# Projecting the second batch of a pair during the score rows of the first, in a mixture-of-experts and attention kernel

**Profiler page.** The page is one execution under the profiler, slowest core; times in us unless marked ns, Lnnn a source line. Parts: engine busy times, 40 slices in busy tenths (PEclk is TensorE's granted clock), DMA queues, the critical chain, the costliest instruction groups (busy, mean ns, idle before and its releaser), DMA issues.

```text
span 677.6 us, 14591 instructions
## 1 busy us (share of the span) xinstructions
PE 513.6 (76%) x3817; PEld 458.2 (68%) x3818; DVE 363.7 (54%) x1752; ACT 339.6 (50%) x686; POOL 455.1 (67%) x487
## 2 busy tenths in 40 slices
PE   3405100799969999687884599858999999999696
PEld 2305000799959999555672357646998989998696
DVE  5797710133223555646679835676467453655662
ACT  5123000477746777664553545553755557766400
POOL 2067777777777777677765777773777736777762
PEclk9655555799989999889995889987989999999889
DMA  8999911699958998311111111115877657998794
GB/s 311 369 309 363 409 63 50 217 289 287 287 190 261 290 289 266 124 53 52 56 48 31 41 53 52 55 51 164 280 241 230 210 171 233 286 268 258 221 341 144
DMA packets 80639, 134.07 MB, mean 198 GB/s; under 512 B 12432, under 2 KB 37584, under 8 KB 78544
## 3 DMA queue, kind: packets, MB, share of 16 engines
q1 hardware_dynamic: 64320, 95.70, 43.4%
q0 software_dynamic: 15616, 36.73, 17.2%
q10 hardware_dynamic: 656, 1.08, 0.4%
HBM read 64.26 MB, written 69.21 MB: 197 GB/s over the span
## 4 chain that ended last, share of the span: by engine, by line
PE 40%; POOL 30%; issue 13%; DVE 11%; ACT 4%; DMA 2%; ACTq 0%; DVEq 0%; POOLq 0%
POOL sorted_in L447 18%; POOL yg L463 11%; PE bank L600 9%; PE bank L611 8%; PE bank L587 4%; PE bank L684 4%; PE bank L759 3%; PE bank L736 3%; DVE res L1315 2%; PE bank L749 2%; ACT xln L829 1%; DVE stats L1043 1%; PE bank L525 1%; DVE runs L1134 1%; DVE left L1067 1%
## 5 line engine op out<-in xcount | busy, mean ns | idle before, releaser
L447 POOL DMA_INDIRECT sorted_in<-xln,pos x256 | 250.6, 979 | 126.9 <-issue 77.1
L463 POOL DMA_INDIRECT yg<-sorted_out,pos x192 | 185.4, 966 | 75.3 <-issue 74.2
L1340 DVE COPY wk<-keys_sb 128x128 f32 x512 | 88.1, 250 | 174.0 <-PE bank L600 159.7
L600 PE MATMUL bank<-sxT,wk 128*128 128x128 f32 x1024 | 139.1, 280 | 4.3 <-ACT sxT L899 4.3
L611 PE MATMUL bank<-vals_sb,hT 128*128 x1024 | 136.2, 277 | 0.0
L600 PEld LDWEIGHTS bank<-sxT,wk 128*128 128x128 f32 x1024 | 127.6, 196 | 6.1 <-ACT sxT L899 5.8
L611 PEld LDWEIGHTS bank<-vals_sb,hT 128*128 128x128 f32 x1024 | 125.4, 193 | 0.6 <-issue 0.2
L587 PE MATMUL bank<-ident,xin 128*128 128x128 f32 x512 | 80.5, 283 | 58.0 <-DMA xin<-sorted_in 51.1
L899 ACT COPY sxT<-bank 128x512 f32<-128x512 f32 x128 | 75.4, 590 | 88.7 <-PE bank L587 87.1
L587 PEld LDWEIGHTS bank<-ident,xin 128*128 128x128 f32 x512 | 62.3, 146 | 61.5 <-issue 59.8
L913 ACT COPY yout<-bank 128x512 f32<-128x512 f32 x128 | 75.0, 586 | 46.8 <-PE bank L611 38.1
(11 more groups left out here) (161 smaller groups left out, 579.0 us busy)
## 6 DMA issues: line engine op xcount, KB each, us to landing
xin<-sorted_in SPq DMA_DIRECT2D x128, 256.0 KB
sorted_out<-yout SPq DMA_DIRECT2D x124, 256.0 KB
sorted_in<-work SPq DMA_DIRECT2D x16, 1024.0 KB, 12.4
sorted_in<-xln,pos POOLq DMA_INDIRECT x256, 2.2
yg<-sorted_out,pos POOLq DMA_INDIRECT x192
res<-in_L_attn_x_dram SPq DMA_DIRECT2D x8, 256.0 KB, 6.0
out_dram<-res SPq DMA_DIRECT2D x8, 256.0 KB, 3.5
sorted_out<-yout ACTq DMA_DIRECT2D x4, 256.0 KB
```

Source lines behind the costliest of these rows:

```text
L447: nc.gpsimd.indirect_dma_start(out=Xs[h], out_offset=bass.IndirectOffsetOnAxis(ap=pos[:, t, k:k + 1], axis=0), in_=xln[:, t, :], in_offset ...
L463: nc.gpsimd.indirect_dma_start(out=yg[:, m % YR, k, :], out_offset=None, in_=Ys[h], in_offset=bass.IndirectOffsetOnAxis(ap=pos[:, h * HT + ...
L600: last = nc.tensor.matmul(bank23[:, s, q * P:(q + 1) * P], wk[:, u, q, :], sxT[:, s, q * P:(q + 1) * P], start=True, stop=True)
L1340: last = nc.vector.tensor_copy(wk[:, s, q, :], keys_sb[:, bass.ds(e, 1), :].rearrange("p o d -> p (o d)"))
```

**Timings so far.**

- time, median of 3 runs: 676.88 us (675.98 to 678.42)
- the profiled execution: 679.38 us, its span 677.6 us
- busy: TensorE, VectorE, ScalarE, GpSimd: 513.6 (76%), 363.7 (54%), 339.6 (50%), 455.1 (67%) us
- chain that ended last, by engine: PE 40%, POOL 30%, issue 13%, DVE 11%, ACT 4%, DMA 2%
- chain, its first lines: POOL L447 (scatter) 18%, POOL L463 (gather) 11%, PE L600 9%, PE L611 8%
- granted TensorE clock, mean: 0.872

**Task.**

```python
x = x + 0.5 * _L0_ffn_ref(_layernorm(x), expert_sel, keys, values)    # top-4 of 64 experts, relu, gates
x = x + _L0_attn_ref(_layernorm(x), Wq, bq, Wk, bk, Wv, bv)           # causal, one head, per batch of 1024 rows
x = x + 0.5 * _L0_ffn_ref(_layernorm(x), expert_sel, keys, values)
```

**Change tried.** The attention goes batch by batch. The prelude handles the first two chunks only. The statistics, normalising and shifts of the other two run during the score rows of the first batch; they are turned when tile 6 of that batch is reached and projected around tile 7, into PSUM banks that the scores of the first batch have left. The second batch's score rows start after that. The combinings of gathered tiles are placed anew: those that the second pair's last two chunks need come after its first and second score tiles, and in the first pair one pair of tiles is combined after every third score tile from tile 3 on.

The core of the diff:

```diff
+        def project_place(c):
+            return ((bank67[:, 1, :], bank23[:, 0, :], bank23[:, 1, :]),
+                    (bank45[:, 0, :], bank45[:, 1, :], bank67[:, 0, :]),
+                    (bank67[:, 0, :], bank67[:, 1, :], bank45[:, 0, :]),
+                    (bank45[:, 1, :], bank01[:, 0, :], bank01[:, 1, :]))[c]
...
# TensorE
-                for c in range(2 * BC + 1):
-                    if c < 2 * BC:
-                        turn_chunk(base + c, bank01[:, c % 2, :], pair * HT + c * CH)
-                    if c >= 1:
-                        project(c - 1)
+                for c in range(BC):
+                    turn_row(c)
+                for c in range(BC):
+                    project(c)
...
-                    if j == 0:
-                        pe.wait_ge(q_ready, 2 * BC * (pair + 1))
+                    if i == 0:
+                        pe.wait_ge(q_ready, 2 * BC * pair + (row + 1) * BC)
...
-                    if j + 2 < 2 * BT:
+                    if j % BT + 2 < BT:
                         scores(j + 2)
...
+                    if j == BT - 2:
+                        turn_row(BC)
+                        turn_row(BC + 1)
+                    if j == BT - 1:
+                        project(BC)
+                    if j % BT + 1 < BT:
                         turn_probs(j + 1)
...
                     weigh(j)
+                    if j == BT - 1:
+                        project(BC + 1)
+                        scores(BT)
+                        scores(BT + 1)
+                        turn_probs(BT)
# ScalarE
+                spread_of(1)
+                turned_of(0)
+                rows_of(1)
+                project_out(0)
+                turned_of(1)
+                project_out(1)
...
+                    if j == BT - 2:
+                        turned_of(BC)
+                        turned_of(BC + 1)
+                    if j == BT - 1:
+                        project_out(BC)
+                        project_out(BC + 1)
+                        exps(BT)
+                        exps(BT + 1)
+                        probs_out(BT)
...
+                    if j in (2, 3):
+                        spread_of(BC + j - 2)
+                    if j == 4:
+                        rows_of(BC)
                     for c, part in along.get(j, ()):
                         route_part(HALVES + pair, c, part)
+                    if j == 5:
+                        rows_of(BC + 1)
# VectorE
+                    if r == 1 and g == NG - 1:
+                        shifts(ATT_BASE[0], 0)
...
+                if pair == 0:
+                    attend_spread(pair, 1)
                 else:
...
                     dve.wait_ge(ranks_out, HALVES + pair)
                     slots_of(0, slice(CH, HT))
+                shifts(ATT_BASE[pair] + 1, 1)
+                values_out(0)
+                values_out(1)
+
+                def second_row(j):
+                    if j in (0, 1):
+                        if pair == 1:
+                            combine_next((BC + j + 1) * CH)
+                        elif j == 0:
+                            combine_pair(HT - LAG, HT - LAG)
+                        attend_spread(pair, BC + j)
+                    elif j in (2, 3):
+                        shifts(ATT_BASE[pair] + BC + j - 2, j % 2)
...
+                    if j == BT - 1:
+                        values_out(BC)
                     me.did(nc.vector.reciprocal(rinv[:, j % 2, :], rowsum[:, j % 4, :]))
...
+                    if j == BT - 1:
+                        values_out(BC + 1)
+                        largest(BT)
+                        largest(BT + 1)
+                    second_row(j)
                     between(j)
                     alongside(j)
...
-            attend(0, lambda j: combine_next(min(4 + j // 3 * 2, YR)))
+            attend(0, lambda j: combine_next(j // 3 * 2))
```

More of the change, by code:

```diff
@@ L190, in moe_attention_macaron_kernel, with turn_place @@
         bank67 = pb("bank67", [P, 2, 512])
+        def turn_place(c):
+            return bank01[:, c % 2, :] if c < BC else bank45[:, c % 2, :]
+        def project_place(c):
[3 more added lines that the diff above has]
+                    (bank45[:, 1, :], bank01[:, 0, :], bank01[:, 1, :]))[c]
         def spread_place(t):
@@ L690, in attend @@
                 base = ATT_BASE[pair]
-                place = ((bank67[:, 1, :], bank23[:, 0, :], bank23[:, 1, :]),
-                         (bank45[:, 0, :], bank45[:, 1, :], bank67[:, 0, :]))
                 def project(c):
@@ L702, in project @@
                         pe.wait_ge(ranks_out, HALVES + pair)
[L703 to L708, removed]
+                    to_q, to_k, to_v = project_place(c)
                     nc.tensor.matmul(to_q, wT[:, 0, :], nT[:, c % 2, :], start=True, stop=True).then_inc(q_mm, 1)
@@ L714, in project, with turn_row @@
                     last.then_inc(chunk_mm, 1)
-                for c in range(2 * BC + 1):
-                    if c < 2 * BC:
-                        turn_chunk(base + c, bank01[:, c % 2, :], pair * HT + c * CH)
-                    if c >= 1:
-                        project(c - 1)
+                def turn_row(c):
+                    turn_chunk(base + c, turn_place(c), pair * HT + c * CH)
+                for c in range(BC):
+                    turn_row(c)
+                for c in range(BC):
+                    project(c)
                 score_bank = (bank45, bank67)
@@ L725, in scores @@
                     z, row, i = pair * 2 * BT + j, j // BT, j % BT
-                    if j == 0:
-                        pe.wait_ge(q_ready, 2 * BC * (pair + 1))
-                        pe.wait_ge(k_ready, 2 * BC * (pair + 1))
-                        pe.wait_ge(v_ready, 2 * BC * (pair + 1))
+                    if i == 0:
+                        pe.wait_ge(q_ready, 2 * BC * pair + (row + 1) * BC)
+                        pe.wait_ge(k_ready, 2 * BC * pair + (row + 1) * BC)
+                        pe.wait_ge(v_ready, 2 * BC * pair + (row + 1) * BC)
                     if j >= 2:
@@ L773, in attend @@
                         pe.wait_ge(nT_ready, ROUTE_BASE[r] + 2)
-                    if j + 1 < 2 * BT:
+                    if j == BT - 2:
[4 more added lines that the diff above has]
+                    if j % BT + 1 < BT:
                         turn_probs(j + 1)
@@ L929, in attend @@
                 score_bank = (bank45, bank67)
-                place = ((bank67[:, 1, :], bank23[:, 0, :]), (bank45[:, 0, :], bank45[:, 1, :]))
                 def project_out(c):
@@ L934, in project_out @@
                     row, half = c // BC, c % BC
-                    to_q, to_k = place[c % 2]
+                    to_q, to_k, _ = project_place(c)
                     act.wait_ge(q_mm, n + 1)
@@ L943, in attend @@
                 base = ATT_BASE[pair]
-                if pair == 0:
-                    norm_steps(base, 2 * BC, 0, lambda c: project_out(c - 1) if c else None, ahead=True)
-                else:
+                spread_of = lambda c: inverse_spread(base + c, c % 2)
+                rows_of = lambda c: normalise(base + c, c % 2, pair * HT + c * CH)
+                turned_of = lambda c: copy_turned(base + c, c % 2, turn_place(c))
+                if pair == 1:
                     act.wait_ge(scattered[1], 16 * TOP * HT)
[L949 to L962, removed]
+                    spread_of(0)
+                    rows_of(0)
+                spread_of(1)
[4 more added lines that the diff above has]
+                project_out(1)
                 def exps(j):
@@ L1169, in route @@
                 if r == HALVES:
-                    shifts(ATT_BASE[1] + 1, 1)
                     me.wait()
@@ L1395, in experts @@
                         attend_spread(0, 0)
+                    if r == 1 and g == NG - 1:
+                        shifts(ATT_BASE[0], 0)
             def attend(pair, between):
-                place_v = (bank23[:, 1, :], bank67[:, 0, :])
                 def values_out(c):
@@ L1403, in values_out @@
                     nc.vector.tensor_tensor(V[:, c // BC, (c % BC) * CH:(c % BC + 1) * CH, :],
-                                            place_v[c % 2].rearrange("p (q d) -> p q d", d=D),
+                                            project_place(c)[2].rearrange("p (q d) -> p q d", d=D),
                                             bv_r[:, :].unsqueeze(1).to_broadcast([P, CH, D]), ALU.add).then_inc(v_ready, 1)
                 if pair == 0:
[L1409 to L1422, removed]
-                else:
[L1425 to L1432, removed]
+                    attend_spread(pair, 1)
+                else:
                     dve.wait_ge(ranks_out, HALVES + pair)
                     slots_of(0, slice(CH, HT))
-                    for c in range(1, 2 * BC):
-                        values_out(c)
+                shifts(ATT_BASE[pair] + 1, 1)
[3 more added lines that the diff above has]
+                    if j in (0, 1):
```

(9 more changed lines are left out.)

**Effect.** The edit cost 2.5% of the run time.

The changed kernel takes 693.98 us (median, 693.21 to 695.14) against 677.37 us for the kernel before (median of four runs): a ratio of 1.0248, 95% interval 1.0223 to 1.0273. It is slower by 16.6 us, where 2 us were forecast. The profiled execution took 693.96 us, its span is 692.2 us; the busy times have hardly changed (TensorE 518.9, VectorE 364.8, ScalarE 340.6, GpSimd 453.2 us), so most of what was added is waiting.

A forecast was written before the change was run, and what follows sets the result against it. The prediction took the end to be set by a chain of both halves' attention and routing, then GpSimd's last scatter. Its terms, -23 + 16 + 7.5 + 2 = +2.5 us, gave 679.5 us, range 670 to 687.

The forecast's parts named there:

- The chain through the two attention stages reaches the end one for one: Both halves' attention and routing, then GpSimd's last scatter: attention gains or losses reach the end in full; GpSimd idles 10.48 us before it.
- The shorter preludes save 11.5 us each: First turned chunk to first score: 21.4 and 27.6 us fall to an estimated 10 and 16 us, 23 us saved in all.
- The break between the two rows costs about 8 us in each half: Second score row waits for two projections and evictions; with turns and pipeline refilling, about 8 us a half, 16 us in all.
- Of about 10 us of VectorE work moved into the second half's first row, 7.5 us shows: Three combinings and two statistics passes between the first two score tiles' row maxima: about 10 us, some 7.5 us showing.
- A combining at the end of the first half's rows costs 2 us: First half, end of its rows, ahead of the routing: one combining there adds about 2 us.

**Why the prediction was wrong.**

The attention of a half is cut here into four stretches: the prelude (first turned chunk to first score), the first row (the eight score tiles of the first batch, up to the turn of the last tile's probabilities), the passage (up to the turn of the second batch's third tile) and the rest.

**The main cause.** VectorE work, combinings of gathered tiles and layer-norm statistics, that had stood in the prelude, beside TensorE's projections, was put between the row maxima of the first row's score tiles. With that work moved back beside the projections, and all else of the change kept, the kernel took 680.82 us instead of 693.98: 13.2 of the 16.6 us that the change cost. The converse agrees: 9.67 us of VectorE work whose result nobody reads, put into the second half's first row of the kernel before, made that row 9.86 us longer and the kernel 9.0 us slower.

The mechanism is in the timeline of VectorE of the changed kernel, second half (L1449 is the row maximum, L1335 a combining, L1064 the statistics):

```profile
399.51 0.87 DVE L1064 BATCH_NORM_STATS2 stats<-res 128x6 f32<-128x128 f32 x4
401.11 0.68 DVE L1449 TENSOR_REDUCE nmax<-bank 128x1 f32<-128x512 f32 x1
...
402.17 4.28 DVE L1335 SCALAR_TENSOR_TENSOR res<-yg,gate,res 128x128 f32<-128x128 f32 x16
406.48 0.87 DVE L1064 BATCH_NORM_STATS2 stats<-res 128x6 f32<-128x128 f32 x4
408.09 0.82 DVE L1449 TENSOR_REDUCE nmax<-bank 128x1 f32<-128x640 f32 x1
```

The scores of the tile with 640 columns were in PSUM at 399.82 us, when their last matmul ended; their maximum was taken at 408.09, since the maximum of the tile before, two combinings and a pass of statistics stood ahead of it. In the kernel before (L1441 is its row maximum) VectorE waited for the scores of that tile, which were there at 404.17 us, and took their maximum at once:

```profile
404.20 0.82 DVE L1441 TENSOR_REDUCE nmax<-bank 128x1 f32<-128x640 f32 x1 [0.71 <-PE bank L739]
```

The Trainium skill says (PSUM — Partial Sum Buffer, "Engine vs sequencer instructions") that VectorE's queue is strictly first in, first out; the trace agrees, with the 8.27 us by which the changed kernel's maximum came after its scores. ScalarE cannot take the exponential without the maximum, TensorE cannot turn the probabilities without the exponential, and the next scores wait for their bank. The waits of ScalarE and of TensorE from the first score of the first row to the first score of the second (us in total, times, longest us):

```profile
ACT work L978 <- DVE nmax L1449: 10.2, 4, 5.0
PE bank L752 <- ACT work L978: 7.7, 3, 4.5
```

Before, from the first score of the first row to the first score of the second, ScalarE waited 2.1 us for maxima and TensorE 0.3 us for exponentials.

Where the second half's first row lost its 12.95 us is seen when it is cut once more, at the turns of the fifth and the sixth tile's probabilities (columns: stretch, us, busy us of TensorE, its weight loads, VectorE, ScalarE and GpSimd with instructions, granted clock, DMA share, GB/s). Before:

```profile
398.17:406.46 8.29, 7.96 (x44) 5.25 (x45) 4.05 (x11) 4.66 (x14) 6.46 (x7) 1.00 0.17 57
406.46:409.47 3.01, 3.01 (x20) 2.17 (x19) 1.38 (x3) 1.59 (x3) 2.14 (x3) 1.00 0.13 44
409.47:416.06 6.59, 6.11 (x45) 4.83 (x44) 4.58 (x16) 3.87 (x7) 5.02 (x6) 1.00 0.14 50
```

After:

```profile
393.83:409.88 16.05, 8.34 (x45) 5.20 (x45) 13.36 (x55) 4.91 (x15) 12.71 (x11) 0.96 0.13 45
409.88:415.62 5.74, 5.74 (x18) 4.04 (x19) 1.52 (x5) 2.31 (x7) 4.29 (x5) 0.52 0.18 59
415.62:424.67 9.05, 6.76 (x51) 5.48 (x50) 4.79 (x18) 7.74 (x17) 6.92 (x8) 1.00 0.15 51
```

The delay by VectorE's work is 7.76 us, for 9.31 us of work; 2.73 us is the same TensorE work at half the clock; 2.46 us is at the end, where TensorE turns the second batch's chunks and waits 2.29 us for their normalised rows. With the VectorE work moved back the three pieces took 8.29, 3.01 and 9.04 us: the first two losses are gone and the third stays.

**Step by step.**

- *The chain through the two attention stages reaches the end one for one.* Right: the last scatter began 15.57 us later and the span grew by 14.6 us.
- *The shorter preludes save 11.5 us each.* Nearly right: 9.03 and 10.75 us. In the second half 6.72 us of the remaining prelude is TensorE waiting for the second chunk's normalised rows, because VectorE now computes the slots of all 16 tiles (where their rows go when they are scattered) ahead of that chunk's shift.
- *The break between the two rows costs about 8 us in each half: two projections with their evictions, the turns, and refilling the pipeline.* The size was near: the passage grew by 7.03 and 6.56 us. One part of the reason was wrong: with the break alone, all projections left in the prelude, the time was as before (ratio 0.9986, 0.9963 to 1.001). The growth is the two projections and their evictions. With only those moved, the second half lost 6.53 us in the passage and gained 9.01 us in the prelude; the kernel took 682.62 us all the same, 5.2 more than before, with 5.30 us lost in the first half, whose rows met combinings that had to wait for gathered rows. So the late projections by themselves are shown neither to cost time nor to save it.
- *Of about 10 us of VectorE work moved into the second half's first row, 7.5 us shows; the sum has no other loss in the first rows.* This is the step that failed. As a delay of the chain the 7.5 us came near, with 7.76 us measured, but no reason was given for the part left out, so this agreement may be luck. What had no term in the sum is the rest of what that work sets off: 2.73 us of lower TensorE clock behind the stall, and the first half's row, which grew by 4.54 us, from 21.60 to 26.14, and was back at 21.42 us with the work moved out. All in all the work at that place cost 13.2 us and not 7.5. The turns of the second batch's chunks and the wait for their normalised rows, 2.46 us at the end of the second half's first row, had no term there either.
- *A combining at the end of the first half's rows costs 2 us.* The rest of that half's rows grew by 1.97 us, with two combinings more in it (VectorE busy 18.19 instead of 13.86 us), and the routing behind it by 1.58 (17.70 to 19.28 us), though it had held a combining before as well. This is read from the two traces alone.

With the preludes (-19.8), the first rows (+17.5), the passages (+13.6) and the late combinings with their routing (+3.6) the list comes to +14.9 us; the forecast had -23, +7.5, +16 and +2. Of the 12.4 us between the two sums, 10.0 lie in the first rows.

**What stays open.** The 3.4 us by which the kernel with the work moved out is still slower than before. Its second half is faster than before (74.72 against 76.11 us), its first half slower (76.29 against 74.26 us), where the stretch with the late combinings, the rest of the rows, took 25.61 instead of 21.98 us. That points to them, but they were not moved by themselves. In its one trace 2.15 us more lie before the first turn, where the changed kernel, with the same code up to there, was only 0.32 us late: single traces differ by that much.

**What to carry to other kernels.**

An engine's idle share in a stretch is not room: ask whether the stretch runs as a chain through that engine, and what stands in its queue ahead of the next link. VectorE was busy only 10.02 of the 17.89 us of the second half's first row, yet some 9.3 us of its work, nearly free beside the projections (0.4 us), cost 10.5 us between the row maxima there: 7.8 as delay and 2.7 through TensorE's clock. And a pipeline that is drained and filled again need not cost anything: here it cost nothing that could be measured.

**What was not expected of the hardware.**

The stall of TensorE also slowed what came after it. In the changed kernel, in the second half's first row, TensorE was busy 2.66 of the 7.20 us from 402.70 to 409.90, and then ran at a granted clock of 0.51, about its level of 1.2 GHz, where it had 1.00 in that row before:

```profile
402.70:409.90 7.20, 2.66 (x16) 1.82 (x16) 6.48 (x28) 1.55 (x4) 6.01 (x4) 0.91 0.11 36
...
409.88:415.60 5.72, 5.72 (x18) 4.02 (x19) 1.52 (x5) 2.31 (x7) 4.27 (x5) 0.51 0.18 59
```

The turn, weighing and scores that fill this stretch took 3.01 us at a granted clock of 1.00 in the kernel before, and 5.72 us here. So some 2.7 us of the first row's 12.95 us is the clock, set off by VectorE's delay: with the work moved out the row ran at 1.00, and the same turn, weighing and scores took 3.01 us. With VectorE work added to the kernel before, TensorE stood still for 3.25 us at the same place, and the same stretch then ran at 0.64 and took 4.70 us.
